# One expert read by index from its fp32 weights, with no bf16 copy of it made

### What does this kernel compute?

```python
# x: (4, 2048, 2048) fp32
q, k, v = proj(Wq, bq), proj(Wk, bk), proj(Wv, bv)      # 16 heads of 128
q, k = _apply_rotary(q, cos, sin), _apply_rotary(k, cos, sin)
attn = softmax(einsum('bhqd,bhkd->bhqk', q, k) * scale)
out = einsum('bhqk,bhkd->bhqd', attn, v)
x = _layernorm(x + einsum('bsd,ed->bse', out, Wo) + bo)
...
top_k_index = top_k(sigmoid(x @ Wg.T) + bias, 2)        # 8 experts
h1 = einsum('th,efh->tef', x, W1)
h3 = einsum('th,efh->tef', x, W3)
g = silu(h1) * h3 * expert_w[:, :, None]
x = _layernorm(x + einsum('tef,ehf->th', g, W2))
```

### What does the change do?

Expert 4 gets no bf16 copy. The scratch holds five experts, so 60 conversions are left, four for each head. In each expert stage there are three more indirect loads, of 4 MB each (one for W1, W3 and W2), straight from the fp32 input into the same bf16 buffers, with an index that is in bounds only where the stage begins expert 4; the old index is then out of bounds. A bf16 load of a buffer waits on GpSimd until the fp32 load of the same buffer and stage has landed (or has been skipped), and TensorE waits for both. To have these apart in time, the fp32 load is issued where the buffer comes free, and the bf16 load one step of TensorE later (W1: after `pe_h3` instead of `pe_h1`; W2: after the next `pe_h1`). VectorE computes the second index in seven more small steps. `Wo` is loaded as before, as fp32 and by GpSimd.

```diff
-DS_OH, DS_ONP, DS_GIDX, DS_END = 15, 51, 67, 69
+DS_OH, DS_ONP, DS_GIDX, DS_END = 15, 51, 67, 76
...
-    s_we = nc.dram_tensor("we_bf", [6 * 128, MLP * 2], BF16, kind="Internal").ap()
+    s_we = nc.dram_tensor("we_bf", [5 * 128, MLP * 2], BF16, kind="Internal").ap()
...
-    CV_ORDER = (1, 6, 2, 5, 3, 4)
+    CV_ORDER = (1, 6, 2, 5, 3)
+    DIRECT = 4
...
         for dc in range(NDC):
+            if dc == 0:
+                t.wait_ge(wds[gr][w], 16 * (loads(n) - 1))
...
     def pool_weights(g, n, c, lim_w):
         gr = grp(n)
+        g.wait_ge(wds[gr][c // 2], 16 * (loads(n) - 1))
...
+    def pool_direct(g, n, w, lim_d):
+        gr = grp(n)
+        g.indirect_dma_start(
+            (w1b, w3b, w2b)[w][gr].ap(), None, d_we,
+            bass.IndirectOffsetOnAxis(ap=A(didx, n, 1), axis=0),
+            element_offset=w * 16384, bounds_check=lim_d,
+            oob_is_err=False).then_inc(wds[gr][w], 16)
...
-            for j in range(5 * h, min(5 * h + 5, 72)):
+            for j in range(4 * h, 4 * h + 4):
                 pool_convert(g, j)
...
         for c in range(4):
             g.wait_ge(wls[0][c], 16)
+        pool_direct(g, 0, 0, lim_d)
+        pool_direct(g, 0, 1, lim_d)
+        for c in range(4):
             pool_weights(g, 0, c, lim_w)
...
         g.wait_ge(sem.pe_h1, 1)
+        pool_direct(g, 1, 0, lim_d)
         pool_weights(g, 1, 0, lim_w)
         pool_weights(g, 1, 1, lim_w)
-        pool_first(g, 1, 2)
         g.wait_ge(sem.pe_h3, 1)
+        pool_direct(g, 1, 1, lim_d)
         pool_weights(g, 1, 2, lim_w)
         pool_weights(g, 1, 3, lim_w)
+        pool_first(g, 1, 2)
         pool_first(g, 1, 3)
         for c in range(2):
             g.wait_ge(wls[1][c], 16)
-            pool_weights(g, 2, c, lim_w)
+        pool_direct(g, 2, 0, lim_d)
...
         for n in range(1, NSEQ):
-            m = following(n)
+            m, f = following(n), following(n - 1)
+            if m < NSEQ:
+                g.wait_ge(sem.pe_h1, n + 1)
+                pool_direct(g, m, 0, lim_d)
...
+                pool_weights(g, n if n > 2 else 1, 4, lim_w)
+                pool_weights(g, n if n > 2 else 1, 5, lim_w)
...
+            if m < NSEQ:
+                g.wait_ge(sem.pe_h3, n + 1)
+                pool_weights(g, m, 0, lim_w)
+                pool_weights(g, m, 1, lim_w)
+                pool_direct(g, m, 1, lim_d)
             if n + 3 < NSEQ:
                 g.wait_ge(sem.pe_xgT, 2 * (n + 2))
                 pool_gather(g, n + 3, lim_x)
-            if m < NSEQ:
-                g.wait_ge(sem.pe_h1, n + 1)
-                pool_weights(g, m, 0, lim_w)
-                pool_weights(g, m, 1, lim_w)
...
             pool_scatter(g, n - 1, 0, lim_y)
             pool_scatter(g, n - 1, 1, lim_y)
...
             if m < NSEQ:
-                g.wait_ge(sem.pe_h3, n + 1)
                 pool_weights(g, m, 2, lim_w)
                 pool_weights(g, m, 3, lim_w)
-            if following(n - 1) < NSEQ:
+            if f < NSEQ:
                 g.wait_ge(sem.pe_w2, 4 * n)
-                pool_weights(g, following(n - 1), 4, lim_w)
-                pool_weights(g, following(n - 1), 5, lim_w)
+                pool_direct(g, f, 2, lim_d)
```

More of the change, by code:

```diff
@@ L54 @@
     cv0 cv1 wo0 wo1 wo2 wo3 wo4 wo5 wo6 wo7
-    wa0 wa1 wa2 wa3 wa4 wa5 wb0 wb1 wb2 wb3 wb4 wb5 gat0 gat1 sca0 sca1
+    wa0 wa1 wa2 wa3 wa4 wa5 wb0 wb1 wb2 wb3 wb4 wb5 da0 da1 da2 db0 db1 db2 gat0 gat1 sca0 sca1
     dve_acc dve_ao dve_cos dve_hl dve_m2 dve_max dve_mm dve_mq dve_rope dve_sin dve_sq
@@ L103, in build_program @@
     widx = nc.alloc_sbuf_tensor("widx", [128, NSEQ], U32)
+    didx = nc.alloc_sbuf_tensor("didx", [128, NSEQ], U32)
     gate = nc.alloc_sbuf_tensor("gate", [128, NSEQ], F32)
@@ L225, in build_program @@
            (sem.wb0, sem.wb1, sem.wb2, sem.wb3, sem.wb4, sem.wb5))
+    wds = ((sem.da0, sem.da1, sem.da2), (sem.db0, sem.db1, sem.db2))
     fins = (sem.fin0, sem.fin1, sem.fin2, sem.fin3, sem.fin4, sem.fin5, sem.fin6, sem.fin7)
-    CV_ORDER = (1, 6, 2, 5, 3, 4)
+    CV_ORDER = (1, 6, 2, 5, 3)
+    DIRECT = 4
     def grp(n):
@@ L556, in pe_w2 @@
         for hb in range(4):
+            if hb == 0:
+                t.wait_ge(wds[gr][2], 16 * (loads(n) - 1))
             if hb % 2 == 0:
@@ L923, in dve_lists @@
         v.wait_ge(sem.dve_step, 61)
-        v.tensor_tensor(widx.ap(), wi_.ap(), ne_.ap(), ALU.add).then_inc(sem.dve_step, 1)
+        v.tensor_tensor(wi_.ap(), wi_.ap(), ne_.ap(), ALU.add).then_inc(sem.dve_step, 1)
         v.wait_ge(sem.pe_disp, 1)
@@ L935, in dve_lists @@
         v.tensor_copy(gidx.ap(), tok.ap()).then_inc(sem.dve_step, 1)
-        v.scalar_tensor_tensor(wi_.ap(), A(dp_, 4 * NSEQ, NSEQ), -1.0, tok.ap(),
+        v.scalar_tensor_tensor(A(jr_, 0, NSEQ), A(dp_, 4 * NSEQ, NSEQ), -1.0, tok.ap(),
                                ALU.mult, ALU.add).then_inc(sem.dve_step, 1)
         v.wait_ge(sem.dve_step, 68)
-        v.scalar_tensor_tensor(sidx.ap(), wi_.ap(), 2.0 * TL + 128, sid.ap(),
+        v.scalar_tensor_tensor(sidx.ap(), A(jr_, 0, NSEQ), 2.0 * TL + 128, sid.ap(),
                                ALU.add, ALU.add).then_inc(sem.dve_step, 1)
+        v.tensor_scalar(A(rr_, 0, NSEQ), ex_.ap(), float(DIRECT), 4096.0, ALU.is_equal,
+                        ALU.mult).then_inc(sem.dve_step, 1)
+        v.tensor_scalar(A(sq_, 0, NSEQ), ex_.ap(), float(DIRECT), -128.0, ALU.is_ge,
+                        ALU.mult).then_inc(sem.dve_step, 1)
+        v.wait_ge(sem.dve_step, 71)
+        v.tensor_tensor(wi_.ap(), wi_.ap(), A(rr_, 0, NSEQ), ALU.add).then_inc(sem.dve_step, 1)
+        v.tensor_tensor(ne_.ap(), ne_.ap(), A(rr_, 0, NSEQ),
+                        ALU.subtract).then_inc(sem.dve_step, 1)
+        v.wait_ge(sem.dve_step, 73)
+        v.tensor_tensor(widx.ap(), wi_.ap(), A(sq_, 0, NSEQ), ALU.add).then_inc(sem.dve_step, 1)
+        v.tensor_scalar(ne_.ap(), ne_.ap(), A(dcst, C_P, 1), 4096.0 + 128 * (DIRECT + 1),
+                        ALU.add, ALU.add).then_inc(sem.dve_step, 1)
+        v.wait_ge(sem.dve_step, 75)
+        v.tensor_copy(didx.ap(), ne_.ap()).then_inc(sem.dve_step, 1)
     def dve_xgT(v, n):
@@ L1180, in pool_convert @@
         e = CV_ORDER[j // 12]
+        r = e - 1 if e < DIRECT else e - 2
         col = (j % 12) * 4096
@@ L1183, in pool_convert @@
             g.wait_ge(cvs[j % 2], 16 * (j // 2))
-        g.dma_start(s_we[(e - 1) * 128:e * 128, col:col + 4096],
+        g.dma_start(s_we[r * 128:r * 128 + 128, col:col + 4096],
                     d_we[e * 128:e * 128 + 128, col:col + 4096],
@@ L1234, in pool_prog @@
     def pool_prog(g):
-        lim_w, lim_x, lim_y = g.to_reg(6 * 128 - 1), g.to_reg(TL - 1), g.to_reg(2 * TL + 127)
+        lim_w, lim_x, lim_y = g.to_reg(5 * 128 - 1), g.to_reg(TL - 1), g.to_reg(2 * TL + 127)
+        lim_d = g.to_reg(NE * 128 - 1)
         g.memset(ones_r_f.ap(), 1.0).then_inc(sem.ones, 1)
@@ L1293, in pool_prog @@
         g.wait_ge(sem.dve_step, DS_END)
-        g.wait_ge(sem.cv0, 16 * 36)
-        g.wait_ge(sem.cv1, 16 * 36)
+        g.wait_ge(sem.cv0, 16 * 30)
+        g.wait_ge(sem.cv1, 16 * 30)
         for c in range(4):
             g.wait_ge(wls[0][c], 16)
+        pool_direct(g, 0, 0, lim_d)
+        pool_direct(g, 0, 1, lim_d)
+        for c in range(4):
             pool_weights(g, 0, c, lim_w)
@@ L1303, in pool_prog @@
             g.wait_ge(wls[0][c], 16)
+        pool_direct(g, 0, 2, lim_d)
+        for c in range(4, 6):
             pool_weights(g, 0, c, lim_w)
         g.wait_ge(sem.pe_h1, 1)
+        pool_direct(g, 1, 0, lim_d)
         pool_weights(g, 1, 0, lim_w)
         pool_weights(g, 1, 1, lim_w)
-        pool_first(g, 1, 2)
         g.wait_ge(sem.pe_h3, 1)
+        pool_direct(g, 1, 1, lim_d)
         pool_weights(g, 1, 2, lim_w)
         pool_weights(g, 1, 3, lim_w)
+        pool_first(g, 1, 2)
         pool_first(g, 1, 3)
@@ L1322, in pool_prog @@
         for n in range(1, NSEQ):
-            m = following(n)
+            m, f = following(n), following(n - 1)
+            if m < NSEQ:
+                g.wait_ge(sem.pe_h1, n + 1)
+                pool_direct(g, m, 0, lim_d)
+            if n == 1:
+                pool_weights(g, 2, 0, lim_w)
+                pool_weights(g, 2, 1, lim_w)
+                for c in range(2, 4):
+                    g.wait_ge(wls[1][c], 16)
+                pool_direct(g, 2, 1, lim_d)
+            else:
+                pool_weights(g, n if n > 2 else 1, 4, lim_w)
+                pool_weights(g, n if n > 2 else 1, 5, lim_w)
+            if n == 2:
+                for c in range(4, 6):
+                    g.wait_ge(wls[1][c], 16)
+                pool_direct(g, 2, 2, lim_d)
+            if m < NSEQ:
[3 more added lines that the diff above has]
+                pool_direct(g, m, 1, lim_d)
             if n + 3 < NSEQ:
@@ L1326, in pool_prog @@
                 pool_gather(g, n + 3, lim_x)
-            if m < NSEQ:
-                g.wait_ge(sem.pe_h1, n + 1)
```

(16 more changed lines are left out.)

### Where does the old version spend its time?

The page is one execution under the profiler, slowest core; times in us unless marked ns, Lnnn a source line. Parts: engine busy times, 40 slices in busy tenths (PEclk is TensorE's granted clock), DMA queues, the critical chain, the costliest instruction groups (busy, mean ns, idle before and its releaser), DMA issues.

```text
span 1840.2 us, 25783 instructions; the slowest of 8 cores (1818.1 to 1840.2 us)
## 1 busy us (share of the span) xinstructions
PE 1532.2 (83%) x8477; PEld 799.4 (43%) x8477; DVE 793.1 (43%) x1167; ACT 618.6 (34%) x998; POOL 384.4 (21%) x383
## 2 busy tenths in 40 slices
PE   3799999999998997999874895377997899899910
PEld 1455555555554554555421452133443444444400
DVE  0176667776666774677630445111110111111136
ACT  0145555555554554555570221010111111111113
POOL 2000000000000000000011321242443343343244
PEclk8799999999999998999987997698998999999965
DMA  9969999999999999999999799993979639882778
GB/s 144 180 81 114 113 117 116 124 112 112 123 113 122 111 111 123 116 114 110 113 136 179 173 243 227 180 162 103 299 241 308 238 110 345 277 343 69 238 250 333
DMA packets 78222, 314.03 MB, mean 171 GB/s; under 512 B 20880, under 2 KB 21008, under 8 KB 66192
## 3 DMA queue, kind: packets, MB, share of 16 engines
q0 software_dynamic: 68592, 254.49, 80.1%
q1 hardware_dynamic: 9504, 57.91, 9.2%
HBM read 623.87 MB, written 120.59 MB: 405 GB/s over the span
## 4 chain that ended last, share of the span: by engine, by line
DMA 63%; PE 28%; issue 3%; DVE 2%; POOL 1%; another core or an unknown queue 1%; ACT 0%; SPq 0%; ACTq 0%; POOLq 0%; DVEq 0%
DMA we_bf<-we_t 44%; PE pb L284 27%; DMA o_rows<-ost,sidx 6%; DMA xT<-x_t 4%; DMA wo_sb<-wo_t 2%; DMA fb<-o_rows 2%; DMA w_b<-we_bf,widx 1%; DMA w_a<-we_bf,widx 1%; DMA w_b<-we_t 1%; PE pb L524 1%; DVE fb L963 1%; DMA ybuf<-x_rows 0%; PE pb L549 0%; DVE fst L966 0%
## 5 line engine op out<-in xcount | busy, mean ns | idle before, releaser
L1074 ACT ACTIVATE ex<-pb,mq_sb 128x512 bf16<-128x512 f32 x512 | 323.4, 683 | 289.1 <-PE pb L284 275.7
L684 DVE TENSOR_TENSOR acc<-acc,ex 128x1024 f32<-128x1024 f32 x210 | 256.1, 1220 | 131.5 <-ACT ex L1074 129.2
L284 PE MATMUL pb<-xT,wk_sb 128*128 128x512 bf16 x1024 | 263.0, 388 | 0.0
L284 PE MATMUL pb<-wv_sb,xT 128*128 128x256 bf16 x2048 | 252.7, 274 | 0.0
L284 PEld LDWEIGHTS pb<-wv_sb,xT 128*128 128x128 bf16 x2048 | 200.7, 99 | 52.2 <-issue 1.7
L1184 POOL DMA_DIRECT2D we_bf<-we_t x72 | 49.7, 690 | 765.7 <-DMA we_bf<-we_t 755.8
L284 PE MATMUL pb<-xT,wq_sb 128*128 128x512 bf16 x512 | 135.0, 396 | 65.0 <-DMA xT<-x_t 40.3
L284 PE MATMUL pb<-w_a,xgT 128*128 128x512 bf16 x768 | 172.0, 383 | 5.2 <-DMA w_a<-we_bf,widx 4.6
L1174 ACT ACTIVATE ost<-pb,gate 128x512 f32<-128x512 f32 x92 | 62.8, 687 | 330.2 <-PE pb L284 264.7
L284 PE MATMUL pb<-w_b,xgT 128*128 128x512 bf16 x704 | 157.2, 382 | 17.9 <-DMA w_b<-we_bf,widx 17.9
L284 PE MATMUL pb<-ex,vbuf 128*128 128x512 bf16 x512 | 157.6, 385 | 12.1 <-DVE aoT L700 12.1
(11 more groups left out here) (171 smaller groups left out, 1544.8 us busy)
## 6 DMA issues: line engine op xcount, KB each, us to landing
we_bf<-we_t POOLq DMA_DIRECT2D x72, 1024.0 KB, 19.4
w_a<-we_t POOLq DMA_DIRECT2D x6, 2048.0 KB, 23.4
w_b<-we_t POOLq DMA_DIRECT2D x6, 2048.0 KB, 23.2
wq_sb<-wq_t POOLq DMA_DIRECT2D x16, 512.0 KB, 21.0
wk_sb<-wk_t POOLq DMA_DIRECT2D x16, 512.0 KB, 25.0
xT<-x_t POOLq DMA_DIRECT2D x16, 512.0 KB, 15.7
wv_sb<-wv_t POOLq DMA_DIRECT2D x8, 1024.0 KB, 22.7
wo_sb<-wo_t POOLq DMA_DIRECT2D x8, 1024.0 KB, 51.5
```

Source lines behind the costliest of these rows:

```text
L284: return t.matmul(o, lhsT, rhs, start=first, stop=last, skip_group_check=True)
L684: v.tensor_tensor(acc.ap(), acc.ap(), ex[n % 4].ap(), ALU.add).then_inc(sem.dve_acc, 1)
L1074: s.activation(A(ex[n % 4], qb * 512, 512), bank(qb), AF.Exp, bias=mq_sb.ap()[:, h % 2:h % 2 + 1], scale=SCALE).then_inc(sem.act_exp, 1)
```

### How fast was the old version?

| | before |
|---|---|
| median of 3 runs | 1826.7 us |
| profiled execution, own time | 1842.47 us |
| span of its slowest core (spans 1818.1 to 1840.2) | 1840.2 us |
| PE busy | 1532.2 us (83%) |
| POOL busy | 384.4 us (21%) |
| DMA queue q0 (GpSimd's), share of 16 engines | 80.1%, 254.49 MB |
| chain of waits: DMA `we_bf<-we_t` | 44% |
| chain of waits: PE L284 | 27% |
| HBM read / written | 623.87 / 120.59 MB |

### Faster or slower?

The edit cost 4.7% of the run time.

The changed kernel took 1914.4 us (median of 4 runs, the lowest 1907.5) where the kernel before took 1827.6 us: the ratio is 1.0471, with a 95% interval of 1.0438 to 1.0503. It is slower by 4.7%, or 86 us by the ratio, and lies above the range of 1782 to 1838 us.

A forecast was written before the change was run, and what follows sets the result against it. TensorE was taken to bound most of the span, with transfers running full beside it in the attention stage. The sum was 1826.7 - 48 + 24 + 8 + 2 = 1812.7 us; predicted 1812 us, range 1782 to 1838.

The forecast's parts named there:

- The gain in the attention stage: Attention stage: fewer conversions free some 22 us each of the Wq and Wo waits, plus clock; 48 us gained.
- Expert 4: Expert stages: 12 MB by casting load takes 74 us instead of 38, scatters come late; 24 us lost.
- The start of the experts: First expert loads: a skipped fp32 load must return before the bf16 load, w_b loads come later; 8 us lost.
- the last term of the sum: Expert stages: three more issues a stage on GpSimd and seven small VectorE steps; 2 us lost.
- The strongest way to the other side: Expert stages: GpSimd's waits double a 26.4 us wait, full 36 us, twice 8 us paid; 1845 us (over 2% slower: 0.07).

### Why was the prediction wrong?

**The main cause.** A bf16 load may only be issued once the fp32 load of the same buffer has come back, and GpSimd does that waiting in its program order, 23 times for each of three buffers. At almost all of them nothing is loaded, yet the empty load comes back behind whatever is in the queue: after 2.9 us when that is empty, after 13.9 us behind 4 MB. Where this was followed in the trace, at a change of expert, it held back the other group's loads and the scatters that free the output buffer, on which TensorE then waited. With every fp32 load skipped and the waits kept, the kernel took 1862 to 1880 us; with the same number of skipped loads (of two elements a row) and nobody waiting 1784 to 1788 us; with neither 1785 us. So the waits for loads that mostly bring nothing cost 77 to 95 us, the largest term by far. The fp32 bytes and the cast of expert 4 are second, 32 us: with expert 4 read from a bf16 copy at the same places, and waited for, the kernel was 2.95% slower than the one before and not 4.71%.

**The gain in the attention stage: right.** I put it at 48 us: the wait for Wq, that for Wo and a little clock. With only the conversions left out and the expert stages as before, the kernel took 1773 us, which by the ratio of 0.9751 is 45 us less than the one before (the medians, 1825 and 1773, are 52 us apart). On core 3 the wait for Wq went from 17.6 us to none and that for Wo from 22.2 to 4.9 us; the granted clock in the stretch of the Wo loads was 0.89 (core 3) where it had been 0.82 (core 4). That a transfer stage can be nearly full and yet most of its relief is hidden was read rightly.

**Expert 4: the right mechanism, sized too small.** I charged 36 us of transfer time and, as part of it was to be hidden, 24 us. Three fp32 loads, each back some 29 us after issue, are 86 us or more and not the 74 that I took from the rate of the Wo loads. From the thirteenth expert stage to the last the changed kernel took 58 us longer than the one before. Of these, 35 go with the fp32 bytes and the cast (with a bf16 copy at the same places they are gone) and some 23 with the waits. I had written that GpSimd would stand still and the scatters come late; TensorE's 28.1 us behind the load of W3 is that, and alone exceeds my 24.

**The start of the experts: 8 us predicted, 31 measured** up to the fourth stage. 12 of it is the new order of issues, which alone made this part 128.7 us long where it had been 116.3, and 18 the waits. The row for this was in hand: even before, a skipped load took 24.1 us behind others. The change puts one more such round trip ahead of the bf16 load, in turn for three buffers, and I charged a third of one.

**The step that failed** is the last term of the sum: "three more issues a stage on GpSimd and seven small steps on VectorE cost 2 us". The issues do cost nothing, as the kernel with skipped loads and no waits showed. But the waits that go with them come back at each change of expert, in stages that have nothing to do with expert 4, and the sum had no term for those. With all fp32 loads skipped they are 27 us from the fourth stage to the thirteenth (237.2 beside 210.0 us) and 23 from there to the last (244.5 beside 221.5). The strongest way to the other side did name it, and gave it 26 us. Its total was added wrongly besides: with a second 26.4 us, all 36 us of expert 4 and twice the 8 us, the sum is 1859 us and not 1845; even that is 49 us under the lowest run. Charging a wait by what its load moves, instead of by what stands ahead of it in the queue, is the error under all three.

**The sum again, in terms of the stages**, at the median core: the experts start 58 us sooner. Waits for skipped loads make the stages 67 us longer (626.0 us with all fp32 loads skipped and waited for, 559.1 with the new order alone), the order 6 (559.1 beside 553.2 with the order of before), and the fp32 bytes with more standing at expert 4 42 (668.2 in the changed kernel beside 626.0). These are 115 us, from which the 3 come off by which the stages were shorter with the order of before (553.2 beside 555.8), so 112 less 58, or 54 us. The time is that of the slowest core, and there the stages took 691.8 us, 23.6 over the median; before, the slowest was 6.7 over it. That makes some 71 us, where the two profiled executions are 65 us apart (1907.9 and 1842.5). The measured 86 us is larger because the profiled execution of the kernel before was 15 us above its median, and that of the changed one 6 us below. Why core 3 is hit hardest wasn't tried.

### What carries over to other kernels?

A skipped transfer that is waited for takes the time of what is ahead of it in its queue (2.9 us with none, 13.9 us behind 4 MB), and if the engine that waits also issues other traffic, it holds that up too: price each place by what stands in the queue there, and not by the bytes of the transfer. That is an upper bound: with all of them skipped, GpSimd stood still for 204 us on the slowest core, and the kernel lost 77 to 95. Ask first whether the wait orders anything: here at most one of the two loads that it kept apart ever wrote the buffer. When data comes by one of two paths, let only the places that can need the rare path have its load and its wait; here that took 57 of 69 loads away and 64 us with them. And read the profile of the issuing engine before such a change: where it waits for other engines it is ahead of them, and a wait on a transfer turns that lead into a delay.

### What did the runs show of the hardware that was not expected?

- The HBM read figure of the page counts skipped loads. It rose from 623.87 to 1177.52 MB with the change, and it is the same 1177.52 MB when all 69 fp32 loads are out of bounds. 69 loads of 8.39 MB are 579 MB, and 12 conversions less are 25 MB, which makes the 554. A skipped load was back in 2.9 us, in which 8.39 MB would need 2,900 GB/s; the bytes were not moved. In bf16 (half the bytes) the figure was 888.11 MB, with skipped rows of two elements 598.77 MB.
- A casting indirect load of 4 MB (written; 8 MB read) needed 28.6 to 29.2 us with little beside it in its queue: 144 to 147 GB/s written, 287 to 293 read. A full stretch of bf16 expert loads ran at 333 GB/s. By bytes written the rate is less than half, by bytes read it is not far below, so the doubled bytes may be most of it; cast and bytes were not told apart. The Trainium skill (DMA: Bandwidth & Descriptors, Bandwidth) has 79.0 us for 16 MB, in a table that names no cast and was measured with the other core of the pair idle; by that 4 MB would be some 20 us, an estimate from that page. No run here shows a 4 MB load alone without a cast.
- In the last part of the expert stages, expert 4's loads cost 4 us more than skipped ones when they read bf16 (248.8 beside 244.5 us), and 35 us more again with doubled bytes and the cast (283.8). A load that is back before TensorE needs the buffer would be free, which would explain it; that was not shown.
